# The combined node pass: three slots in each ring, and a bias row added by TensorE in place of GpSimd's bias product

## The chip, the cores and the metric

The kernel runs on one core of one Trainium2 chip. The metric is the device time of one execution in microseconds; the time of a kernel is the median of several executions. Five engines work side by side and meet at semaphores: TensorE (PE in the rows, its weight loads PEld), VectorE (DVE), ScalarE (ACT), GpSimd (POOL) and SyncE (SP), which here only issues DMAs. ScalarE issues DMAs too (ACTq).

## The reference

Four graph layers run over 50000 nodes with 128 features and 25000 edges; each adds its result to the node features and normalises every row (layernorm). The pass in question closes the third layer and opens the fourth. Of the third layer:

```python
agg = jax.ops.segment_sum(h[src], dst, num_segments=N)
conv = agg @ W * norm_dst[:, None] + b
sfeat = (nfeat @ W + b) / (in_deg + 1.0)[:, None]
out = conv + sfeat
return out + h_e                 # h_e: mean of the edge features
...
x = _layernorm(x + layer2(x, ...), axis=-1)
# the fourth layer begins with
xt = (x @ W3.T + bias).reshape(n, H, C)
alpha_src = jnp.sum(xt * a_src, axis=-1)
alpha_dst = jnp.sum(xt * a_dst, axis=-1)
```

An earlier phase has put `agg @ W * norm_dst + h_e` into the DRAM table `agg`. What is left for the pass is, per node, v = agg + x + b + (x @ W + b) / (in_deg + 1); x3 = layernorm(v); and x3 times a matrix of 136 columns (xt, and four alphas each for source and destination).

## The kernel before

**Tiling.** The 50000 nodes are 30 chunks of 13 x 128 rows and a tail of 80 rows. A chunk is a tile of 128 partitions by 13 x 128 numbers. `X2L` holds the chunk of x2n (x with one column more), `YL` that of `agg`, `VC` the sum v, `X3` the normalised rows, `O3` the 136 columns. In the rows all of these lie in one big buffer, `big`.

**Order.** Each engine goes through the chunks by `lagged(eng, one, two)`: `one` of chunk c+1, then `two` of chunk c. The loop body holds two chunks, since each ring has two slots. Nothing but semaphores ties the engines to each other. The halves are:

- SyncE loads chunk c into `X2L` and `YL` (L1622, L1623) once the transposes of the slot's last chunk are done (`d_t`) and its statistics too (`d_st`).
- GpSimd, `add` (c+1): copies 13 columns of the table 1 + 1/(in_deg+1) (L1633), adds x to `YL` (L1635), forms the bias product, bias row times these columns, as a tile of 13 x 128 (L1638), and adds it to `YL` (L1643). `scale` (c): four small operations make the layernorm's factor and offset (L730 to L736).
- TensorE, `turn` (c+1): transposes the 13 blocks of x2n in groups of 4, 4, 4, 1 (L1759) and multiplies each by W2 (L1769). The transposes of the next group are issued ahead of the products of this one. `transform` (c): the same with the rows of `X3`, in groups of 3, 3, 3, 3, 1 (L1780, L1790).
- ScalarE, `turned` (c+1): copies each group of transposes from PSUM into `HT` or `OT` in turn (L1714). `normed` (c): 13 activations write `X3` (L745), a DMA stores x3 (L1722), five copies serve the transform (L1728), and two DMAs store xt and the destination alphas (L1731, L1732).
- VectorE, `rows` (c+1): v = product * 1/(in_deg+1) + `YL` (L1685), then statistics (L717, L722). `transformed` (c): adds the transform's bias into `O3` (L1696).

`HT` and `OT` are two tiles, so ScalarE's third copy waits for the first product group, and its fourth for the second. An f32 product or transposition appears on TensorE as matmul records; a product of 128 columns is two records, a transposition one.

Of the kernel before, what the change touches and what calls it, by code (L numbers as in the profile page):

```python
# [7 lines left out]
P, D = 128, 128  # L8
# [27 lines left out]
def build(nc, x0, src, dst, ea, ew, w0, b0, w1, b1, gamma, beta, w2, b2, we, be, coef, linw, linb, asrc, adst, out):  # L36
# [8 lines left out]
    def sem(name):  # L45

        phase.append(nc.alloc_semaphore(name=name))
        return phase[-1]
# [19 lines left out]
    with ctx:  # L68
# [1308 lines left out]
        with nc.Block() as block:  # L1377
# [179 lines left out]


        DX = D + 2 * HEADS
        X2L, YL, VC, X3, O3 = areas([D + 1, D, D, D, DX])  # L1560
        at = 2 * NJ * (4 * D + 1 + DX)
# [12 lines left out]
        R1 = big[:, at + 40:at + 40 + NJ]  # L1574
        at += 60
        BT = big[:, at:at + NJ * D].rearrange("p (j f) -> p j f", f=D)
        d_w, d_p, d_m, d_ready, d_r1, d_r1b = (sem("d_" + n) for n in "w p m ready r1 r1b".split())
        d_ld, d_x2y, d_st, d_ps, d_rdy, d_x3, d_o, d_sx, d_so = (sems("dd_" + n, 2) for n in (
            "ld x2y st ps rdy x3 o sx so".split()))
        d_t, d_tc, d_z, d_v1, d_u, d_uc, d_q, d_oc = (sem("d_" + n) for n in "t tc z v1 u uc q oc".split())  # L1580
        TR, UB = (HT, OT), (5, CAR)
# [8 lines left out]

            return per * (CHUNKS if c is None else c)

        def lagged(eng, one, two):

            one(0, 0, 0)
            with eng.Fori(0, CHUNKS // 2 - 1) as i:
                for s in range(2):
                    one(2 * i + s + 1, 1 - s, i + s)
                    two(2 * i + s, s, i)
            m = CHUNKS // 2 - 1  # L1600
            one(CHUNKS - 1, 1, m)
            two(CHUNKS - 2, 0, m)
            one(None, 0, m + 1)
            two(CHUNKS - 1, 1, m)
            two(None, 0, m + 1)

        with nc.Block() as block:
            @block.sync
            def _(sp):
                with nc.allow_non_contiguous_dma(reason="short columns"):  # L1610
                    sp.dma_start(W2, w2).then_inc(d_w, 16)
                    sp.dma_start(B2, b2.partition_broadcast(P)).then_inc(d_w, 16)
                    sp.dma_start(LW, linw.rearrange("b o i -> o b i")).then_inc(d_w, 16)
                    sp.dma_start(CF, coef.partition_broadcast(P)).then_inc(d_w, 16)
                    sp.dma_start(AC[:, 0, :], asrc.rearrange("b q h c -> (q h c) b")).then_inc(d_w, 16)
                    sp.dma_start(AC[:, 1, :], adst.rearrange("b q h c -> (q h c) b")).then_inc(d_w, 16)
                    sp.dma_start(AC[:, 2, :], linb.rearrange("b o -> o b")).then_inc(d_w, 16)
                for c, s, n in chunks(sp):
                    np_, nj = size(c)
                    sp.wait_ge(d_t, before_chunk(c, QA))  # L1620
                    sp.wait_ge(d_st[s], 2 * n)
                    sp.dma_start(X2L[s][0:np_, 0:nj, :], chunk(x2n, c, D + 1)).then_inc(d_ld[s], 16)  # L1622
                    sp.dma_start(YL[s][0:np_, 0:nj, :], chunk(agg, c, D)).then_inc(d_ld[s], 16)  # L1623

            @block.gpsimd
            def _(pool):
                pool.wait_ge(d_ready, 1)

                def add(c, s, n):
                    np_, nj = size(c)  # L1630
                    y, b = YL[s][0:np_, 0:nj, :], BT[0:np_, 0:nj, :]
                    steady(pool, 32 * n + 32)
                    nc.gpsimd.tensor_copy(R1[0:np_, 0:nj], columns(nsrc, c)).then_inc(d_r1, 1)  # L1633
                    pool.wait_ge(d_ld[s], 32 * n + 32)
                    nc.gpsimd.tensor_tensor(y, y, X2L[s][0:np_, 0:nj, 0:D], ALU.add).then_inc(d_x2y[s], 1)  # L1635
                    steady(pool, 2 * n + s + 1)
                    pool.wait_ge(d_r1, 2 * n + s + 1)
                    nc.gpsimd.tensor_tensor(b, wide(B2, np_, nj), R1[0:np_, 0:nj].unsqueeze(2)  # L1638
                                            .to_broadcast([np_, nj, D]), ALU.mult).then_inc(d_r1b, 1)
                    steady(pool, 2 * n + s + 1, 2 * n + 1)  # L1640
                    pool.wait_ge(d_r1b, 2 * n + s + 1)
                    pool.wait_ge(d_x2y[s], 2 * n + 1)
                    nc.gpsimd.tensor_tensor(y, y, b, ALU.add).then_inc(d_x2y[s], 1)  # L1643

                def scale(c, s, n):
                    ln_scale(pool, c, s, n, d_st, d_ps, d_rdy)
                lagged(pool, add, scale)

            @block.vector
            def _(dve):  # L1650
                credit(d_t, QA)
                dve.wait_ge(d_w, 16 * 7)

                nc.vector.tensor_scalar(W3, LW[:, 0, :], CF[:, 0:1], None, ALU.mult)
# [4 lines left out]
                                                                    ALU.mult, ALU.add))  # L1659
                nc.vector.tensor_scalar(B3C, ones[:], A3[:, 2:3], None, ALU.mult)  # L1660
                nc.vector.tensor_copy(IDA[:, 0:D], ident[:])
                nc.vector.tensor_scalar(nsrc[:], rin[:], 1.0, None, ALU.add)
                link(dve, "dve", nc.vector.memset(IDA[:, D:DX], 0.0))
                for k in range(2):
                    for q in range(HEADS):
# [9 lines left out]
                def rows(c, s, n):  # L1675

                    np_, nj = size(c)
                    steady(dve, n, 2 * n + 2)
                    dve.wait_ge(d_x3[s], n)
                    dve.wait_ge(d_x2y[s], 2 * n + 2)  # L1680
                    for q, js in groups(c, 4):
                        dve.wait_ge(d_z, before_chunk(c, QA) + q + 1)
                        for j in js:
                            rc = rin[0:np_, NC_:NCOL] if c is None else rin[:, bass.ds(c * NJ + j, 1)]
                            ins = nc.vector.scalar_tensor_tensor(VC[s][0:np_, j, :], PS[0:np_, SUM + q % 2, j % 4, :],  # L1685
                                                                 rc, YL[s][0:np_, j, :], ALU.mult, ALU.add)
                        ins.then_inc(d_v1, 1)
                    dve.wait_ge(d_v1, before_chunk(c, QA) + len(groups(c, 4)))
                    ln_stats(dve, VC[s], c, s, n, d_st)

                def transformed(c, s, n):
                    np_, nj = size(c)
# [10 lines left out]
                lagged(dve, rows, transformed)  # L1703

            @block.scalar
            def _(act):
                def turned(c, s, n):
                    np_, nj = size(c)
                    for q, js in groups(c, 4):
                        g = before_chunk(c, QA) + q  # L1710
                        act.wait_ge(d_t, g + QA + 1)
                        if not isinstance(g, int) or g >= 2:
                            act.wait_ge(d_z, g - 1 if q else g)
                        nc.scalar.copy(TR[q % 2][:, 0:len(js), 0:np_],  # L1714
                                       PS[:, PA + q % 2, 0:len(js), 0:np_]).then_inc(d_tc, 1)

                def normed(c, s, n):
                    np_, nj = size(c)
                    act.wait_ge(d_o[s], n)
                    ln_apply(act, VC[s], X3[s], c, s, n, d_rdy, d_sx, d_x3)  # L1720
# [12 lines left out]
                lagged(act, turned, normed)  # L1733
                for s in range(2):
                    act.wait_ge(d_sx[s], 16 * (CHUNKS // 2 + 1 - s))
                    act.wait_ge(d_so[s], 32 * (CHUNKS // 2 + 1 - s))

            @block.tensor
            def _(pe):
# [14 lines left out]
                def turn(c, s, n):  # L1754
                    np_, nj = size(c)

                    def turned(q, js):
                        for j in js:
                            ins = nc.tensor.transpose(PS[:, PA + q % 2, j % 4, 0:np_], X2L[s][0:np_, j, 0:D],  # L1759
                                                      ident[0:np_, 0:np_])  # L1760
                        ins.then_inc(d_t, 1)

                    def product(q, js):
                        g = before_chunk(c, QA) + q
                        pe.wait_ge(d_tc, g + 1)
# [29 lines left out]
                lagged(pe, turn, transform)  # L1795
        end_phase()


# [282 lines left out]
```

## Time and profile before

| what | value |
|---|---|
| time, median of 3 runs | 12964.65 us (12957.32 to 13039.44) |
| the profiled execution | 12986.4 us |
| its span, first to last instruction | 12984.3 us |
| TensorE, share of the span busy | 57% |
| GpSimd, share of the span busy | 53% |
| VectorE, share of the span busy | 51% |
| ScalarE, share of the span busy | 11% |
| mean granted TensorE clock | 0.667 |

The shares are averages over some ten phases with different limits. The pass in question is one stretch, from about 11203 to 11815 us after the span's start; the rest of the program is the same in both kernels. The granted clock is the share of full speed, 1 being 2.4 GHz.

### The profile page before, as it was taken

Reading aid. Unit: us, or ns where it says so; the run is one execution under the profiler, and the core shown is the slowest. Engines: PE = TensorE matmul, PEld = TensorE weight load, DVE = VectorE, ACT = ScalarE, POOL = GpSimd, SP = SyncE. Lnnn points to the kernel's source line nnn. Section 1 sums busy time; section 2 is a strip of 40 time slices with the busy share of each in tenths; the row PEclk is TensorE's granted clock in tenths of the full one; section 3 lists DMA queues with packets and bytes.
Section 4 is the critical chain, followed back from the end, with each engine's and each line's share of the span. In section 5 each row is a group of like instructions: output and inputs, shape, how many; then the busy total and the mean of one; then the engine's idle time right before and its main releaser. Section 6 shows DMA issues by size and latency. Waiting matters only on the chain. (4 is left out here: it accounts for less than half of the span.)

```text
span 12984.3 us, 167210 instructions
## 1 busy us (share of the span) xinstructions
PE 7452.4 (57%) x38141; PEld 5749.3 (44%) x38141; DVE 6598.5 (51%) x22596; ACT 1465.3 (11%) x3077; POOL 6868.5 (53%) x6908
## 2 busy tenths in 40 slices
PE   3447666765666765656766566755656345562062
PEld 2347433654434654334644345644435334462042
DVE  5573455455555455554455554555554655452057
ACT  0032000020000020000020000200000320242004
POOL 4662555434655435555435564345654555576646
PEclk8755666677666787666786666776666667786555
DMA  3153444123443133443133442233442421363106
GB/s 114 35 173 114 81 83 82 31 72 69 83 82 76 29 82 72 81 82 64 29 91 76 82 83 52 57 70 78 84 81 40 130 82 50 103 182 76 24 19 248
DMA packets 565579, 1052.35 MB, mean 81 GB/s; under 512 B 190045, under 2 KB 271022, under 8 KB 565288
## 3 DMA queue, kind: packets, MB, share of 16 engines
q0 software_dynamic: 204800, 382.27, 19.3%
q1 hardware_dynamic: 237544, 512.94, 10.8%
q10 hardware_dynamic: 123072, 155.41, 3.6%
q14 instruction: 116, 0.95, 0.0%
q8 instruction: 47, 0.77, 0.0%
HBM read 552.56 MB, written 509.93 MB: 82 GB/s over the span
## 5 line engine op out<-in xcount | busy, mean ns | idle before, releaser
L963 POOL DMA_INDIRECT G<-tab,gidx x4800 | 4561.0, 950 | 4478.1 <-issue 2007.6
L1165 PE MATMUL PS<-G,M 128*128 128x128 f32 x9600 | 2600.4, 410 | 2312.3 <-DVE G L394 1719.5
L1165 PEld LDWEIGHTS PS<-G,M 128*128 128x128 f32 x9600 | 2074.1, 277 | 2902.0 <-DVE G L394 1925.4
L1150 PE MATMUL PS<-G,lring 128*1 128x128 f32 x9600 | 1862.4, 356 | 269.6 <-DMA G<-tab,gidx 224.3
L396 DVE SCALAR_TENSOR_TENSOR G<-G,whole,PS 1x128 f32<-1x128 f32 (+1 forms) x3900 | 1304.0, 334 | 1253.9 <-DMA big<-agg 389.4
L1110 DVE TENSOR_TENSOR Y<-PS,big 128x512 f32<-128x512 f32 x950 | 657.0, 692 | 1428.3 <-remote 1061.6
L417 DVE TENSOR_SCALAR M<-keyrow,keycol,wccol 128x128 f32 (+1 forms) x4804 | 1347.8, 359 | 26.5 <-issue 5.6
L1150 PEld LDWEIGHTS PS<-G,lring 128*1 128x1 f32 x9600 | 880.9, 102 | 962.1 <-DMA G<-tab,gidx 274.4
L1161 PE MATMUL PS<-M,G 128*128 128x128 f32 x2000 | 604.3, 400 | 612.3 <-DVE G L394 605.1
L1119 ACT COPY big<-PS 128x512 f32 x250 | 146.3, 585 | 6931.7 <-remote 6032.4
L1161 PEld LDWEIGHTS PS<-M,G 128*128 128x128 f32 x2000 | 466.2, 287 | 699.0 <-DVE G L394 664.0
L745 ACT ACTIVATE big<-big,nb,rs 128x128 f32<-128x128 f32 x1564 | 615.1, 480 | 522.0 <-POOL nb L736 429.3
L1103 DVE COPY Y<-PS 128x512 f32<-128x512 f32 x250 | 172.9, 691 | 930.1 <-remote 646.9
L396 DVE SCALAR_TENSOR_TENSOR carry<-G,whole,PS 1x128 f32<-1x128 f32 (+1 forms) x1300 | 434.5, 334 | 165.0
L394 DVE COPY G<-carry 1x128 f32<-1x128 f32 (+1 forms) x1300 | 323.4, 249 | 278.6 <-PE PS L1150 181.8
L1125 PE MATMUL PS<-ends,Y 128*128 (+1 forms) x2040 | 389.2, 261 | 0.0
L1125 PEld LDWEIGHTS PS<-ends,Y 128*128 128x128 f32 x2040 | 367.5, 225 | 0.0
L1095 DVE TENSOR_TENSOR big<-PS,bias 128x512 f32 (+1 forms) x200 | 138.1, 690 | 424.8 <-remote 409.3
L1411 POOL DMA_INDIRECT agg<-Y,sidx x200 | 199.0, 995 | 268.7 <-DVE Y L1493 218.9
L437 POOL DMA_INDIRECT G<-in_x,ridx x200 | 201.0, 1005 | 260.7 <-PE PS L568 99.8
L1530 PE MATMUL PS<-big,lring 128*1 128x128 f32 x800 | 174.5, 408 | 276.5 <-DVE big L1454 270.6
L1923 PE MATMUL PS<-ident,AL 128*100 128x128 f32 x8 | 2.0, 423 | 576.4 <-DVE AL L1869 576.4
(422 smaller groups left out, 10743.6 us busy)
## 6 DMA issues: line engine op xcount, KB each, us to landing
tab<-Y SPq DMA_DIRECT2D x1200, 256.0 KB
G<-tab,gidx POOLq DMA_INDIRECT x4800
big<-agg SPq DMA_DIRECT2D x90, 832.0 KB, 12.9
x<-big ACTq DMA_DIRECT2D x60, 832.0 KB, 3.8
big<-x SPq DMA_DIRECT2D x60, 832.0 KB, 8.9
xt_d<-big ACTq DMA_DIRECT2D x30, 858.0 KB, 6.8
x2n<-big ACTq DMA_DIRECT2D x30, 838.5 KB
big<-x2n SPq DMA_DIRECT2D x30, 838.5 KB
```

The lines of the kernel that those rows point to most:

```text
L394: nc.vector.tensor_copy(row0(j), carried).then_inc(made, 1)
L396: nc.vector.scalar_tensor_tensor(carried if jj == GR else row0(j), row0(j - 1), whole[0:1, bass.ds(tile + jj - 1, 1)], local(jj - 1), ALU. ...
L417: return nc.vector.tensor_scalar(M[:, slot, :], keyrow[:, bass.ds(t * P, P)], keycol[:, bass.ds(t, 1)], weights[:, bass.ds(t, 1)], ALU.is_ ...
L437: pool.indirect_dma_start(G[:, j, 0:D], None, x0, bass.IndirectOffsetOnAxis(ap=ridx[:, j:j + 1], axis=0)).then_inc(a_got[j], 16)
L745: ins = nc.scalar.activation(X[0:np_, j, 0:D], V[0:np_, j, :], ACT.Identity, scale=rs[0:np_, s, j:j + 1], bias=nb[0:np_, s, j:j + 1])
L963: pool.indirect_dma_start(G[:, t % RG, 0:D], None, tab_in(k), bass.IndirectOffsetOnAxis(ap=gidx[:, t:t + 1], axis=0)).then_inc(l_got[t % R ...
L1110: nc.vector.tensor_tensor(group_of(Y, q), PS[:, SUM + h, :, :], zt[:, bass.ds(tile * D, GR * D)].rearrange("p (s f) -> p s f", f=D), ALU.a ...
L1125: nc.tensor.matmul(PS[:, ACC1, 0, 0:2], Y[:, GR * h + j, :], here, start=False, stop=False, skip_group_check=True)
L1150: nc.tensor.matmul(PS[0:1, CAR, j, :], lring[:, GR * h + j:GR * h + j + 1], G[:, s, 0:D], start=True, stop=True).then_inc(l_row, 1)
L1161: ins = nc.tensor.matmul(PS[:, PA + h, j, :], G[:, s, 0:D], M[:, GR * h + j, :], start=True, stop=True)
L1165: ins = nc.tensor.matmul(PS[:, SUM + h, j, :], M[:, GR * h + j, :], G[:, s, 0:D], start=True, stop=True)
L1411: pool.indirect_dma_start(agg, bass.IndirectOffsetOnAxis(ap=sidx[:, j:j + 1], axis=0), Y[:, j, :], None, bounds_check=last_node, oob_is_er ...
```

## The change

Every ring of the pass gets three slots, and `one_ahead`, the same order with a loop body of three chunks, takes the place of `lagged`. `VC` is gone: VectorE writes v back into `YL`. A slot's loads wait for the activations that last read it (`d_x3`) in place of its statistics (`d_st`). GpSimd's copy and bias product are gone and its last addition reads the bias row itself. The part of the bias that is multiplied by 1/(in_deg+1) is now put into PSUM by TensorE: ahead of each product group one matmul of a column of ones with the bias row, repeated for each block of the group, and the products accumulate onto it.

```diff
-        X2L, YL, VC, X3, O3 = areas([D + 1, D, D, D, DX])
+        X2L, YL, X3, O3 = areas([D + 1, D, D, DX], slots=SLOTS)
...
-                for c, s, n in chunks(sp):
+                for c, s, n in chunks(sp, SLOTS):
...
-                    sp.wait_ge(d_st[s], 2 * n)
+                    sp.wait_ge(d_x3[s], n)
...
-                    nc.gpsimd.tensor_copy(R1[0:np_, 0:nj], columns(nsrc, c)).then_inc(d_r1, 1)
                     pool.wait_ge(d_ld[s], 32 * n + 32)
                     nc.gpsimd.tensor_tensor(y, y, X2L[s][0:np_, 0:nj, 0:D], ALU.add).then_inc(d_x2y[s], 1)
-                    nc.gpsimd.tensor_tensor(b, wide(B2, np_, nj), R1[0:np_, 0:nj].unsqueeze(2)
-                                            .to_broadcast([np_, nj, D]), ALU.mult).then_inc(d_r1b, 1)
...
-                    nc.gpsimd.tensor_tensor(y, y, b, ALU.add).then_inc(d_x2y[s], 1)
+                    nc.gpsimd.tensor_tensor(y, y, wide(B2, np_, nj), ALU.add).then_inc(d_x2y[s], 1)
...
-                lagged(pool, add, scale)
+                one_ahead(pool, add, scale)
...
-                credit(d_t, QA)
+                credit(d_t, 2 * QA)
...
-                nc.vector.tensor_scalar(nsrc[:], rin[:], 1.0, None, ALU.add)
...
-                            ins = nc.vector.scalar_tensor_tensor(VC[s][0:np_, j, :], PS[0:np_, SUM + q % 2, j % 4, :],
+                            ins = nc.vector.scalar_tensor_tensor(YL[s][0:np_, j, :], PS[0:np_, SUM + q % 2, j % 4, :],
...
                         pe.wait_ge(d_tc, g + 1)
                         if not isinstance(g, int) or g >= 2:
                             pe.wait_ge(d_v1, g - 1 if q else g)
+                        nc.tensor.matmul(PS[0:np_, SUM + q % 2, 0:len(js), :], ones[0:1, 0:np_],
+                                         B2[0:1, :].unsqueeze(1).to_broadcast([1, len(js), D]),
+                                         start=True, stop=False, skip_group_check=True)
                         for j in js:
                             ins = nc.tensor.matmul(PS[0:np_, SUM + q % 2, j % 4, :], TR[q % 2][:, j % 4, 0:np_], W2,
-                                                   start=True, stop=True)
+                                                   start=False, stop=True, skip_group_check=True)
```

On TensorE, in the loop body, this is the turn of one chunk before (L1759 a transposition, L1769 a product; the last column counts equal rows in a row):

```order
L1759 MATMUL PS<-ident,big 128x128 x8
L1765 ISA
L1769 MATMUL PS<-big,HT 128x128 x4
L1759 MATMUL PS<-ident,big 128x128 x4
L1765 REGISTER_ALU
L1769 MATMUL PS<-big,OT 128x128 x4
L1759 MATMUL PS<-ident,big 128x128
L1765 REGISTER_ALU
L1769 MATMUL PS<-big,HT 128x128 x4
L1765 REGISTER_ALU
L1769 MATMUL PS<-big,OT 128x128
```

And the same turn in the changed kernel (L1734 a transposition, L1743 the bias matmul, L1747 a product):

```order
L1734 MATMUL PS<-ident,big 128x128 x8
L1740 ISA
L1743 MATMUL PS<-big,ones 128x512
L1747 MATMUL PS<-big,HT 128x128 x4
L1734 MATMUL PS<-ident,big 128x128 x4
L1740 REGISTER_ALU
L1743 MATMUL PS<-big,ones 128x512
L1747 MATMUL PS<-big,OT 128x128 x4
L1734 MATMUL PS<-ident,big 128x128
L1740 REGISTER_ALU
L1743 MATMUL PS<-big,ones 128x512
L1747 MATMUL PS<-big,HT 128x128 x4
```

A bias matmul of 512 columns now stands ahead of each product group, and with it between the transposes of one group and those of the next.

On GpSimd, in the loop body, this is one chunk's `add` and the `scale` behind it, before:

```order
L1633 COPY big<-nsrc 128x13
L1635 TENSOR_TENSOR big<-big 128x1664
L154 REGISTER_ALU
L1638 TENSOR_TENSOR big<-big 128x1664
L1643 TENSOR_TENSOR big<-big 128x1664
L730 TENSOR_SCALAR rs<-mv 128x13
L731 TENSOR_SCALAR nb<-mv 128x13
```

And in the changed kernel (L1617 adds x, L1620 the bias row):

```order
L1617 TENSOR_TENSOR big<-big 128x1664
L154 ISA
L1620 TENSOR_TENSOR big<-big 128x1664
L154 REGISTER_ALU
L730 TENSOR_SCALAR rs<-mv 128x13
L731 TENSOR_SCALAR nb<-mv 128x13
```

Two of four operations on the tile remain ahead of the scale; the order of `add` and `scale` is the same.

## Rows read from the trace of the kernel before

**Rows 1.** SyncE's line of rows: fifth and thirtieth x2n load (start, duration, what).

```profile
11264.67 0.33 SPq L1622 DMA_DIRECT2D big<-x2n  x1
...
11745.03 0.33 SPq L1622 DMA_DIRECT2D big<-x2n  x1
```

**Rows 2.** Busy time by engine, 480 us: PE, PEld, DVE, ACT, POOL; clock, DMA, GB/s.

```profile
11265.00:11745.00 480.00, 329.89 (x1949) 300.87 (x1948) 245.07 (x1125) 227.16 (x549) 335.90 (x202) 0.80 0.60 180
```

**Rows 3.** GpSimd's line of rows over one chunk; in brackets idle time, and until what.

```profile
11421.35 0.22 POOL L736 TENSOR_TENSOR nb<-nb,rs 128x13 f32<-128x13 f32 x1
...
11425.25 3.39 POOL L1635 TENSOR_TENSOR big<-big 128x1664 f32<-128x1664 f32 x1 [3.52 <-DMA big<-agg]
11428.60 2.98 POOL L1638 TENSOR_TENSOR big<-big 128x1664 f32<-128x1664 f32 x1
11431.72 3.71 POOL L1643 TENSOR_TENSOR big<-big 128x1664 f32<-128x1664 f32 x1
11437.57 0.26 POOL L730 TENSOR_SCALAR rs<-mv 128x13 f32<-128x13 f32 x1 [2.15 <-DVE mv L722]
```

**Rows 4.** ScalarE's line of rows over the same chunk and the next.

```profile
11407.31 0.80 ACTq L1732 DMA_DIRECT2D ad_d<-big  x1
11408.29 0.58 ACT L1714 COPY HT<-PS 128x512 f32<-128x512 f32 x1 [3.04 <-issue]
...
11411.80 5.12 ACT L745 ACTIVATE big<-big,nb,rs 128x128 f32<-128x128 f32 x13
...
11424.92 0.94 ACTq L1732 DMA_DIRECT2D ad_d<-big  x1
11426.37 0.58 ACT L1714 COPY HT<-PS 128x512 f32<-128x512 f32 x1 [3.52 <-issue]
...
11431.55 5.11 ACT L745 ACTIVATE big<-big,nb,rs 128x128 f32<-128x128 f32 x13
```

**Rows 5.** TensorE's waits from 11265 to 11745: us in total, times, longest.

```profile
PE PS L1769 <- ACT HT L1714: 51.7, 25, 2.4
```

**Rows 6.** ScalarE's first copy and activations: first and last of 27 chunks.

```profile
11272.82 0.58 ACT L1714 COPY HT<-PS 128x512 f32<-128x512 f32 x1 [3.68 <-issue]
...
11277.99 5.11 ACT L745 ACTIVATE big<-big,nb,rs 128x128 f32<-128x128 f32 x13
...
11773.14 0.58 ACT L1714 COPY HT<-PS 128x512 f32<-128x512 f32 x1 [3.04 <-issue]
...
11776.58 5.11 ACT L745 ACTIVATE big<-big,nb,rs 128x128 f32<-128x128 f32 x13
```

**Rows 7.** TensorE's line of rows over the two chunks of rows 4.

```profile
11410.36 1.06 PE L1769 MATMUL PS<-big,OT 128*128 128x128 f32 x8
11411.26 0.27 PE L1759 MATMUL PS<-ident,big 128*128 128x128 f32 x1
...
11416.98 1.21 PE L1780 MATMUL PS<-ident,big 128*128 128x128 f32 x6 [3.68 <-ACT big L745]
11418.15 1.73 PE L1790 MATMUL PS<-big,UO 128*128 128x136 f32 x6
...
11429.22 1.92 PE L1769 MATMUL PS<-big,OT 128*128 128x128 f32 x8
...
11431.08 1.06 PE L1769 MATMUL PS<-big,HT 128*128 128x128 f32 x8
```

**Rows 8.** The first activations of the pass, on ScalarE.

```profile
11239.41 5.11 ACT L745 ACTIVATE big<-big,nb,rs 128x128 f32<-128x128 f32 x13 [4.48 <-POOL nb L736]
```

**Rows 9.** VectorE's line of rows: end of the statistics, then the transform's addition.

```profile
11417.02 0.97 DVE L722 BATCH_NORM_AGGREGATE mv<-st 128x2 f32<-128x6 f32 x13
11419.92 0.58 DVE L1696 TENSOR_TENSOR big<-PS,big 128x408 f32<-128x408 f32 x1 [1.93 <-PE PS L1790]
```

**Rows 10.** TensorE's groups by line and shape, whole span: count, busy us, mean ns.

```profile
L1165 PE MATMUL PS<-G,M 128*128 128x128 f32 x9600 | 2600.4, 410 | 2312.3 <-DVE G L394 1719.5 <-issue 575.7 <-DVE G L396 11.1
...
L1006 PE MATMUL PS<-rows,cf 4*128 4x128 f32 x800 | 179.1, 421 | 24.5 <-ACT big L1020 22.0 <-DVE rows L1276 2.5
```

More of the change, by code:

```diff
@@ L1559, in build @@
         DX = D + 2 * HEADS
-        X2L, YL, VC, X3, O3 = areas([D + 1, D, D, D, DX])
-        at = 2 * NJ * (4 * D + 1 + DX)
+        X2L, YL, X3, O3 = areas([D + 1, D, D, DX], slots=SLOTS)
+        at = SLOTS * NJ * (3 * D + 1 + DX)
         W2 = big[:, at:at + D]
@@ L1573, in build @@
         A3 = big[:, at + 32:at + 35]
[L1574 to L1578, printed above, removed]
+        d_w, d_p, d_m, d_ready = (sem("d_" + n) for n in "w p m ready".split())
+        d_ld, d_x2y, d_st, d_ps, d_rdy, d_x3, d_o, d_sx, d_so = (sems("dd_" + n, SLOTS) for n in (
             "ld x2y st ps rdy x3 o sx so".split()))
@@ L1591, in before_chunk @@
             return per * (CHUNKS if c is None else c)
[L1593 to L1605, printed above, removed]
         with nc.Block() as block:
@@ L1630, in add @@
                     np_, nj = size(c)
-                    y, b = YL[s][0:np_, 0:nj, :], BT[0:np_, 0:nj, :]
+                    y = YL[s][0:np_, 0:nj, :]
                     steady(pool, 32 * n + 32)
-                    nc.gpsimd.tensor_copy(R1[0:np_, 0:nj], columns(nsrc, c)).then_inc(d_r1, 1)
                     pool.wait_ge(d_ld[s], 32 * n + 32)
                     nc.gpsimd.tensor_tensor(y, y, X2L[s][0:np_, 0:nj, 0:D], ALU.add).then_inc(d_x2y[s], 1)
-                    steady(pool, 2 * n + s + 1)
-                    pool.wait_ge(d_r1, 2 * n + s + 1)
-                    nc.gpsimd.tensor_tensor(b, wide(B2, np_, nj), R1[0:np_, 0:nj].unsqueeze(2)
-                                            .to_broadcast([np_, nj, D]), ALU.mult).then_inc(d_r1b, 1)
-                    steady(pool, 2 * n + s + 1, 2 * n + 1)
-                    pool.wait_ge(d_r1b, 2 * n + s + 1)
+                    steady(pool, 2 * n + 1)
                     pool.wait_ge(d_x2y[s], 2 * n + 1)
-                    nc.gpsimd.tensor_tensor(y, y, b, ALU.add).then_inc(d_x2y[s], 1)
+                    nc.gpsimd.tensor_tensor(y, y, wide(B2, np_, nj), ALU.add).then_inc(d_x2y[s], 1)
                 def scale(c, s, n):
                     ln_scale(pool, c, s, n, d_st, d_ps, d_rdy)
-                lagged(pool, add, scale)
+                one_ahead(pool, add, scale)
             @block.vector
             def _(dve):
-                credit(d_t, QA)
+                credit(d_t, 2 * QA)
                 dve.wait_ge(d_w, 16 * 7)
@@ L1677, in rows @@
                     np_, nj = size(c)
-                    steady(dve, n, 2 * n + 2)
-                    dve.wait_ge(d_x3[s], n)
+                    steady(dve, 2 * n + 2)
                     dve.wait_ge(d_x2y[s], 2 * n + 2)
@@ L1688, in rows @@
                     dve.wait_ge(d_v1, before_chunk(c, QA) + len(groups(c, 4)))
-                    ln_stats(dve, VC[s], c, s, n, d_st)
+                    ln_stats(dve, YL[s], c, s, n, d_st)
                 def transformed(c, s, n):
@@ L1702, in transformed @@
                     nc.vector.memset(col[0:1, 7:8], 0.0).then_inc(d_o[s], 1)
-                lagged(dve, rows, transformed)
+                one_ahead(dve, rows, transformed)
             @block.scalar
@@ L1710, in turned @@
                         g = before_chunk(c, QA) + q
-                        act.wait_ge(d_t, g + QA + 1)
+                        act.wait_ge(d_t, g + 2 * QA + 1)
                         if not isinstance(g, int) or g >= 2:
@@ L1719, in normed @@
                     act.wait_ge(d_o[s], n)
-                    ln_apply(act, VC[s], X3[s], c, s, n, d_rdy, d_sx, d_x3)
+                    ln_apply(act, YL[s], X3[s], c, s, n, d_rdy, d_sx, d_x3)
                     act.wait_ge(d_x3[s], n + 1)
@@ L1732, in normed @@
                     act.dma_start(chunk(ad_d, c, HEADS), O3[s][0:np_, 0:nj, D + HEADS:DX]).then_inc(d_so[s], 16)
[L1733 to L1736, printed above, removed]
+                one_ahead(act, turned, normed)
+                for s in range(SLOTS):
+                    act.wait_ge(d_sx[s], 16 * (CHUNKS // SLOTS + (1 if s == 0 else 0)))
+                    act.wait_ge(d_so[s], 32 * (CHUNKS // SLOTS + (1 if s == 0 else 0)))
             @block.tensor
@@ L1794, in transform @@
                     two_steps(groups(c, 3), turned, product)
-                lagged(pe, turn, transform)
+                one_ahead(pe, turn, transform)
         end_phase()
```

## The prediction

> **What bounds the kernel now.** The change touches one pass of many, so I first look for that pass in the list of issues and then read only its stretch. SyncE issues the loads of the chunks one by one; from the fifth x2n load at 11264.67 to the thirtieth at 11745.03 lie 25 chunks [rows 1], so a chunk costs 480.36 / 25 = 19.21 us, and thirty of them some 580 of the 12984 us. A per cent of the kernel is 130 us, or 4.3 us on every chunk.
>
> Which engine sets the 19.21? GpSimd is busy longest (335.9 of 480 us [rows 2]), and it is the engine that the change relieves. But busy is not binding. Between two chunks it first stands 3.52 us for a load and later 2.15 us for VectorE's statistics [rows 3]. Whatever it hands over is not waited for either: it finishes a chunk's scale at 11421.35 + 0.22, and ScalarE, the only reader, starts the normalising activations that need it at 11431.55 [rows 3, 4], ten microseconds later. Nor is it the loads: in the list of waits of this stretch TensorE has none on a DMA; its long ones are on ScalarE [rows 5, 7].
>
> What has no gap is a loop of ScalarE and TensorE. Both run the same fixed order: first the "turn" part of the next chunk (transposes of x2n, ScalarE copies them out of PSUM, TensorE multiplies by W2), then the "transform" of this one. ScalarE's line of rows reads: first copy 11408.29, activations from 11411.80, x3 out, five more copies, the last store's issue at 11424.92 + 0.94, next first copy 11426.37 [rows 4]. Each step begins when TensorE or ScalarE finished the one before. From first copy to activations is what I call the turn stage: 3.51 us in this chunk and 5.18 in the next [rows 4]. Over 27 chunks it goes from 5.17 in the first to 3.44 in the last [rows 6], on average 4.36. The difference is the clock: the second product group, 8 records, takes 1.06 us in the short stage and 1.92 in the long one [rows 7]. The granted clock averages 0.80 over the steady stretch [rows 2], a mix of its two levels, 1.2 and 2.4 GHz.
>
> **Removed from GpSimd.** Per chunk a copy of 13 columns and the bias product go, 3.12 us from the product's start to that of the last addition (11428.60 to 11431.72 [rows 3]); the last addition stays and reads the bias row instead of a computed tile, for which I keep its 3.71 us [rows 3]. 30 times, 94 us of engine time. On the path it is worth nothing in the steady loop: GpSimd just waits 3 us longer for the same two events, whose waits come to 3.52 + 2.15 now. One place excepted, the start. There GpSimd does two whole additions before the first scale, and ScalarE's first activations wait 4.48 us for it, once [rows 8]. With two products less (6.2 us) that wait is over, or nearly, when the first chunk's statistics bind instead; these start earlier by one product, less the bias rows that TensorE now has ahead of them. Between 0 and 4.5 us; I take 2.5, near the middle.
>
> **Three slots.** Three rings instead of two let SyncE load up to three chunks ahead; the load of a chunk now waits for the activations of the chunk three earlier, in place of the statistics of the one two earlier. In the rows that is 11416.92 (11411.80 + 5.12) against 11417.99 (11417.02 + 0.97) [rows 4, 9], a microsecond earlier. What a load feeds is GpSimd's addition, which is not waited for, and transposes that come a whole chunk later. So 0 in the loop. The order of the two stages on every engine stays "next chunk first, then this one", so there is no new overlap. The loop body holds three chunks, not two: 14 back-edges become 9. A chunk behind a back-edge waits 0.51 us between the last store's issue and the first copy (11425.86 to 11426.37), one inside the body 0.18 (11408.11 to 11408.29) [rows 4]. 5 x 0.33 = 1.7 us gained. One possible loss: loads and the x3 store are now released by the same event; should that lengthen ScalarE's issue beyond the wait for transposes that follows, it is some tenths per chunk, 10 us in all. I put it at 0 and keep it for the range.
>
> **Added to TensorE.** Four matmuls per chunk, of 512, 512, 512 and 128 columns, whose result the products add onto. Each stands behind the wait for ScalarE's copy, not ahead of it, so none falls into the 2.1 us (51.7 / 25) in which TensorE waits for that copy [rows 5]. The price: a product group has the same 512 columns as one bias matmul (two records of 512 against eight of 128). At full clock its eight records take 1.06, the last one alone 0.27 as a single transpose's record shows [rows 7], so (1.06 - 0.27) / 7 = 0.113 per record and 8 x 0.113 = 0.90 us. At half clock twice, 1.80. That the bias is one row deep should lower this little: elsewhere in this kernel matmuls on 4 rows average 421 ns, those on 128 rows 410, each over the clock that it got [rows 10].
>
> Where they lie: ScalarE's third copy needs the transposes that TensorE issues behind the first product, its fourth those behind the second. So the first two bias matmuls push the turn stage by 2 x 0.90 = 1.80 us (2 x 1.80 = 3.60 at half clock). The third and fourth (0.90 + 0.23) fall into the 5.12 us of activations, in which TensorE idles anyway. VectorE gets its last group 1.1 us later relative to the activations; it had 1.93 us between the end of its statistics and the next work (11417.99 to 11419.92 [rows 9]), so that cover just holds.
>
> The Trainium skill, page "TensorE: Matmul & The Clock Gate", section "Why this matters for your kernels", says that a matmul with few rows lasts as long as one with all 128 rows; only packing several of them into the array gains. The means of [rows 10] agree. By that rule the sum stays as it is; if time went with the rows used, the four would cost next to nothing and the sum would be -4 us.
>
> Full or half clock? At the mix of the stages before (4.36 lies halfway between 3.51 and 5.18) two would cost 2.7. But in the long stage the third product group is back at 1.06 [rows 7]: the slow piece ends inside the stage, and work added behind it runs at full clock. And TensorE's idle time before the transform shrinks from 3.68 us [rows 7] to about 2.6, so I expect no more slow time than now. I take 1.80 and keep 3.60 as the upper end. Turns of chunks 2 to 29 are on the path, 28 x 1.80 = 50.4.
>
> **Sum.** 50.4 - 2.5 - 1.7 = +46 us. The profiled execution took 12986.4 us (2.1 outside its span) and would take 13032.6; the median of the three runs is 12964.65, 21.8 less, and gives 13011, 0.36% slower.
>
> **Rivals.** (a) The denser TensorE keeps its clock, and the kernel gets faster. The transform always begins slow now: its first product group takes 1.73 us for six records [rows 7], about twice what the rate above gives. If the idle time of 2.6 us no longer costs the clock, its transposes, first two product groups and the pieces between gain about 1.9 us, and the turn stage stands at 3.51 + 1.80 = 5.31 against 4.36. Net -0.95 per chunk, 28 times, with the 4.2: -31, 12934. For it: in ten of 27 chunks the 2.1 us wait for ScalarE's copy does not cost the clock (turn stage about 3.5). Against: in the other 17 it does. It decides at the point where more than half of the transforms start at full rate: then the gain passes the bias's cost. (b) GpSimd binds after all, through something that the rows don't name; then 3.1 x 30 = 94 and the back-edges' 1.7 are won: 12869. Against it the ten microseconds above. (c) The clock stays low for the longer stretch: bias 3.60, turn stage at 5.18 in place of 4.36, 4.42 x 28 = 124, less 4: 13085.
>
> **How the numbers follow.** Forecast 0.72, (a) 0.13, (b) 0.03, (c) 0.09; 0.03 for what I have not seen. The range reaches down three quarters of the way to (a), for a clock that holds in part of the chunks, and up nearly to (c): 12955 to 13080. Runs of this kernel spread from 12957 to 13039, and 1% (about what a measurement here can tell from no change) is 130 us: forecast, (a) and most of (c) lie within it. Faster by more than 1% only if something like (b) were true and more: 0.03; slower by more than 1%, beyond (c): 0.05; within: 0.92.
>
> **What would show it.** Chunk period 20.9 us in place of 19.21; turn stage near 5.3 us in short chunks; two records of about 0.43 to 0.6 us each ahead of each product group; activations still 5.1; GpSimd's waits for loads and statistics together 3 us longer or more; TensorE still without waits on DMA. A transform whose first group takes 0.85 speaks for (a), bias records of twice the length for (c), a period under 17 for (b). I am wrong at the root if the turn stage doesn't grow.

## The result and the profile after

The changed kernel takes 13111.68 us against 12973.76 us, medians of ten runs each: ratio 1.0103 [1.0074, 1.0131]. This ratio and those below are worked out from the fast runs of each kernel, so they are not the plain quotients of the medians. The forecast was 13011 us with a range up to 13080.

The first view is SyncE's line of rows: two x2n loads of the steady stretch, 25 chunks apart (start, duration, what).

```profile
11295.26 0.33 SPq L1605 DMA_DIRECT2D big<-x2n  x1
...
11875.57 0.33 SPq L1605 DMA_DIRECT2D big<-x2n  x1
```

580.31 / 25 = 23.21 us for a chunk, where [rows 1] gave 19.21 and the forecast was 20.9. The whole pass, from its first load to the first gather of the next phase, can be read from two rows, one of SyncE and one of GpSimd; the first activations of ScalarE stand between them.

```profile
11230.12 0.36 SPq L1605 DMA_DIRECT2D big<-x2n  x1
...
11265.48 5.11 ACT L745 ACTIVATE big<-big,nb,rs 128x128 f32<-128x128 f32 x13
...
11962.06 1.12 POOL L1793 DMA_INDIRECT G<-xt_d,ridx  x1 [24.12 <-DVE note L162]
```

That is 731.9 us, against 613.2 before (11207.03 to 11820.19). So 118.8 us of the difference lie inside the pass. The first load itself comes 23 us later than before, behind code that both kernels share; its time differs between the profiles anyway (last section), so I compare lengths of the pass from here on.

Busy time over 580 us of the steady stretch, with the columns of [rows 2]:

```profile
11295.00:11875.00 580.00, 516.68 (x2151) 373.79 (x2150) 244.31 (x1126) 227.62 (x551) 256.96 (x150) 0.68 0.49 150
```

TensorE's records fill 89% of the stretch instead of 69%, and yet the granted clock went down from 0.80 to 0.68. GpSimd has 257 us of work in 580 instead of 336 in 480, and nothing came of it. ScalarE's line of rows over one turn, the answer to [rows 4]:

```profile
11329.48 0.58 ACT L1689 COPY HT<-PS 128x512 f32<-128x512 f32 x1 [3.56 <-issue]
11329.96 0.59 ACT L1689 COPY OT<-PS 128x512 f32<-128x512 f32 x1
11333.87 0.58 ACT L1689 COPY HT<-PS 128x512 f32<-128x512 f32 x1 [3.32 <-PE PS L1734]
11338.09 0.27 ACT L1689 COPY OT<-PS 128x128 f32<-128x128 f32 x1 [3.64 <-PE PS L1734]
11338.28 5.11 ACT L745 ACTIVATE big<-big,nb,rs 128x128 f32<-128x128 f32 x13
```

From the first copy to the activations lie 8.80 us, where [rows 4] had 3.51 and 5.18. The third and the fourth copy each wait over 3 us for TensorE. What TensorE does in that time, through the same turn and into the transform:

```profile
11330.12 1.12 PE L1743 MATMUL PS<-big,ones 1*128 1x512 f32 x2 [2.18 <-ACT HT L1689]
11331.17 1.74 PE L1747 MATMUL PS<-big,HT 128*128 128x128 f32 x8
11332.70 1.06 PE L1734 MATMUL PS<-ident,big 128*128 128x128 f32 x4
11333.69 2.07 PE L1743 MATMUL PS<-big,ones 1*128 1x512 f32 x2
11335.69 2.08 PE L1747 MATMUL PS<-big,OT 128*128 128x128 f32 x8
11337.56 0.42 PE L1734 MATMUL PS<-ident,big 128*128 128x128 f32 x1
11337.91 2.07 PE L1743 MATMUL PS<-big,ones 1*128 1x512 f32 x2
11339.91 2.08 PE L1747 MATMUL PS<-big,HT 128*128 128x128 f32 x8
...
11343.44 1.54 PE L1758 MATMUL PS<-ident,big 128*128 128x128 f32 x6
...
11348.87 0.86 PE L1768 MATMUL PS<-big,UO 128*128 128x136 f32 x6
```

The second product group takes 2.08 us and so does the third; in [rows 7] a group took 1.06 or 1.92, and the third was back at 1.06 even in the slow turn. Here the first bias matmul still lasts 1.12 us, the clock falls behind it, and it does not come back inside the turn, although TensorE has hardly stood still. It is back only in the third product group of the transform (0.86 us). One bias matmul at half clock and most of the groups around it too: that is the 8.80.

Not every turn goes like this one. Of the 26 middle turns, 16 do (8.07 to 8.80 us), and in five the first bias matmul is slow as well (9.91 to 10.08). In the other five everything up to ScalarE's fourth copy runs at full clock, and the stage takes 5.81 to 5.83:

```profile
11448.07 1.12 PE L1743 MATMUL PS<-big,ones 1*128 1x512 f32 x2 [2.08 <-ACT HT L1689]
11449.12 1.16 PE L1747 MATMUL PS<-big,HT 128*128 128x128 f32 x8
11450.12 0.60 PE L1734 MATMUL PS<-ident,big 128*128 128x128 f32 x4
11450.65 1.12 PE L1743 MATMUL PS<-big,ones 1*128 1x512 f32 x2
11451.70 1.16 PE L1747 MATMUL PS<-big,OT 128*128 128x128 f32 x8
```

Before, a turn at full clock took 3.51 us. So two bias matmuls cost 2.30 us where the clock is full, and the rest of the longer turns is the clock.

TensorE's waits from 11295 to 11875, in the form of [rows 5]:

```profile
PE PS L1743 <- ACT HT L1689: 51.0, 25, 2.2
PE PS L1758 <- ACT big L745: 8.6, 5, 2.5
PE PS L1768 <- DVE big L1671: 2.9, 8, 0.5
```

The wait for ScalarE's copy is as it was. The idle time before the transform, 3.68 us in [rows 7], is left in five chunks only. And the transform's wait for VectorE is new, though small: 2.9 us in all.

### The profile page after: what moved, and what is told of

It is laid out like the page before. It is cut to its first block and busy times, and to the rows that moved or that the text cites. A ratio compares the mean times of both kernels' runs of the same rounds, so it can differ in the third digit from the quotient of the medians.

```text
span 13122.4 us, 167469 instructions
## 1 busy us (share of the span) xinstructions
PE 7651.9 (58%) x38383; PEld 5818.9 (44%) x38383; DVE 6598.9 (50%) x22595; ACT 1465.6 (11%) x3077; POOL 6775.8 (52%) x6846
```

## The experiments

To compare runs I divide a chunk by ScalarE's rows: the **turn** stage, from the first copy to the activations; the activations, 5.11 us in every run; the **transform** stage, from their end to the issue of the xt store; and the **tail**, up to the next first copy. Means over the 26 middle chunks, and in brackets the shortest and longest:

| run | ratio to before, 95% | pass us | period | turn | transform | tail |
|---|---|---|---|---|---|---|
| before | 1 | 613.2 | 19.21 | 4.35 [3.51, 5.18] | 7.99 [7.44, 8.54] | 1.72 |
| after | 1.0103 [1.0074, 1.0131] | 731.9 | 23.21 | 8.23 [5.81, 10.09] | 8.28 [7.72, 8.80] | 1.67 |
| e1_rows128 | 1.0037 [1.0015, 1.0059] | 654.0 | 20.66 | 5.75 [5.23, 6.92] | 8.18 [6.18, 8.79] | 1.67 |
| e2_slots_only | 1.0014 [0.9995, 1.0034] | 616.8 | 19.37 | 4.37 [3.51, 5.15] | 8.06 [7.43, 8.62] | 1.77 |
| e3_one_row_early | 0.9999 [0.9988, 1.0009] | 620.5 | 19.28 | 4.34 [3.51, 5.17] | 8.03 [7.44, 8.61] | 1.80 |
| e4_rows128_early | 0.9987 [0.9968, 1.0006] | 587.4 | 18.45 | 3.52 [3.51, 3.53] | 7.81 [6.18, 8.82] | 1.97 |
| e5_no_bias | 0.9991 [0.9969, 1.0012] | 607.6 | 19.27 | 4.41 [3.51, 5.17] | 8.01 [7.42, 8.69] | 1.75 |
| e6_rows128_filled | 0.9964 [0.9936, 0.9992] | 555.9 | 17.31 | 3.58 [3.50, 5.15] | 6.19 [6.17, 6.20] | 2.46 |
| e7_one_row_filled | 0.9972 [0.9948, 0.9997] | 584.2 | 18.28 | 3.52 [3.50, 3.54] | 7.92 [6.17, 8.83] | 1.78 |
| e8_before_filled | 0.9967 [0.9935, 0.9999] | 553.3 | 17.27 | 3.52 [3.51, 3.54] | 6.18 [6.16, 6.19] | 2.44 |

The theory after the result: matmuls of one row count for the clock much as if TensorE stood idle. The rivals: the bias matmuls are simply more work than I priced; the three slots do it.

### e1_rows128: the same matmuls with 128 rows

```diff
+        PART = big[:, at + 64:at + 64 + P]
...
+                nc.vector.memset(PART, 1.0 / P)
...
-                        nc.tensor.matmul(PS[0:np_, SUM + q % 2, 0:len(js), :], ones[0:1, 0:np_],
-                                         B2[0:1, :].unsqueeze(1).to_broadcast([1, len(js), D]),
+                        nc.tensor.matmul(PS[0:np_, SUM + q % 2, 0:len(js), :], PART[:, 0:np_],
+                                         B2.unsqueeze(1).to_broadcast([P, len(js), D]),
```

> The changed kernel with one difference: the bias matmul contracts over 128 rows (a tile of 1/128 times the bias row in all 128 partitions) where it contracted over one; columns, count and place are the same. Changed kernel: chunk period 23.2 us, turn stage about 8.5 us, 512-column bias pair 2.07 us; kernel before: 19.2 and 4.36. Theory 'rows': a matmul of one row does not hold TensorE's granted clock, one of 128 rows does. Then the 512-column pair takes about 1.1 us, the turn stage 5.3 to 6.2, the period 20 to 21, and the time is 20 to 50 us above the kernel before. Rival 'work': any four matmuls of that width between ScalarE's copies stretch the stage so that it runs at half clock. Then the period stays at 23 and the time 110 to 140 us above.

Measured: 13000.47 against 12971.48 us, period 20.66. TensorE's line of rows over one turn at full clock; 18 of the 26 middle turns are such, at 5.23 to 5.26 us:

```profile
11276.33 1.13 PE L1745 MATMUL PS<-big 128*128 128x512 f32 x2 [2.15 <-ACT HT L1691]
11277.29 1.05 PE L1749 MATMUL PS<-big,HT 128*128 128x128 f32 x8
11278.18 0.60 PE L1736 MATMUL PS<-ident,big 128*128 128x128 f32 x4
11278.62 1.03 PE L1745 MATMUL PS<-big 128*128 128x512 f32 x2
11279.49 1.05 PE L1749 MATMUL PS<-big,OT 128*128 128x128 f32 x8
```

And busy time over 400 us of its steady stretch, clock in the third column from the right:

```profile
11300.00:11700.00 400.00, 295.53 (x1664) 247.51 (x1662) 192.31 (x886) 178.72 (x433) 197.76 (x115) 0.84 0.61 165
```

Same number, columns and place; the second product group takes 1.05 us, as it does (at most 1.09) even in the eight slower turns (6.89 to 6.92), where the changed kernel has 2.08 in 21 of 26. The clock is 0.84 instead of 0.68. Nothing else in the loop was touched, so one row in place of 128 costs 8.23 - 5.75 = 2.48 us of a turn.

Not all of that is the clock. Between turns at full clock there are already 5.81 - 5.23 = 0.58 us: by the rows, each step from one-row to 128-row work or back takes 0.09 to 0.18 us longer (a bias matmul to its products 1.05 us against 0.87 or 0.96, products to the next transposes 1.00 against 0.89). Why, no run tried. The turn's growth of 3.88 us splits so: 5.81 - 3.51 = 2.30 are work at full clock. The other 1.58 are the clock: the mean lies 2.42 above the turn at full clock, where it lay 4.35 - 3.51 = 0.84 above it before, and with 128 rows lies 0.52. The rival that the work was underpriced holds for 0.50 us of a turn (2.30 against 1.80) and for no more.

### e2_slots_only: three slots, GpSimd keeps the bias product

```diff
-                        nc.tensor.matmul(PS[0:np_, SUM + q % 2, 0:len(js), :], ones[0:1, 0:np_],
-                                         B2[0:1, :].unsqueeze(1).to_broadcast([1, len(js), D]),
-                                         start=True, stop=False, skip_group_check=True)
...
+                    nc.gpsimd.tensor_tensor(b, wide(B2, np_, nj), R1[0:np_, 0:nj].unsqueeze(2)
+                                            .to_broadcast([np_, nj, D]), ALU.mult).then_inc(d_r1b, 1)
...
-                    nc.gpsimd.tensor_tensor(y, y, wide(B2, np_, nj), ALU.add).then_inc(d_x2y[s], 1)
+                    nc.gpsimd.tensor_tensor(y, y, b, ALU.add).then_inc(d_x2y[s], 1)
```

> Only one half of the change: three slots, the loop body of three chunks and the sum written back into YL, with GpSimd's bias product kept and no bias matmul. Theories 'rows' and 'work': the half has no cost, period 19.2 us, time within 10 us of the kernel before (back-edges give 1.7 us). Rival 'slots': the loads that now start together with the x3 store disturb ScalarE's issues or the stage order; then a good part of the 4.0 us per chunk shows here, period 20 or more, time 25 us or more above.

Measured: 12965.36 against 12971.48 us, the ratio's interval holds 1; period 19.37, every stage within 0.07 us of before. The slots neither cost nor give anything that shows, and that rival falls too.

### e3_one_row_early: the first two one-row matmuls in the wait for ScalarE's copy

```diff
                     def product(q, js):
                         g = before_chunk(c, QA) + q
+                        if q == 0:
+                            for k, r in groups(c, 4)[0:2]:
+                                bias_row(k, r)
                         pe.wait_ge(d_tc, g + 1)
+                        if q >= 2:
+                            bias_row(q, js)
```

> The changed kernel with the first two bias matmuls of a chunk (one row each) moved ahead of the wait for ScalarE's first copy, into the 2.1 us in which TensorE waits; the other two stay. Theory 'rows': they now run while the clock falls, both at about 2.0 us or one at 1.1 and one at 2.0, so 1 to 2 us stick out of the gap, and the products behind run at half clock: turn stage 6 to 7.5 us, period 21 to 22.5, time 60 to 110 us above the kernel before. Rival 'work': the same total work in the gap, much the same numbers; this run measures the place, and beside the next run the rows at this place.

This expectation missed: 12962.1 against 12971.48 us, no change that shows. TensorE's line of rows shows where the two matmuls went:

```profile
11404.14 1.99 PE L1742 MATMUL PS<-big,ones 1*128 1x512 f32 x4
11406.63 1.23 PE L1755 MATMUL PS<-big,HT 128*128 128x128 f32 x8 [0.50 <-ACT HT L1689]
11407.66 1.06 PE L1734 MATMUL PS<-ident,big 128*128 128x128 f32 x4
11408.51 1.92 PE L1755 MATMUL PS<-big,OT 128*128 128x128 f32 x8
```

Their 1.99 us fit into the wait, with 0.50 us to spare, so their work is free. And the turn stage is 4.34 us, with the same shortest and longest as before: for the clock the turn went on as if TensorE still stood idle there. I had reckoned that the two matmuls would stick out of the wait and leave the products behind them at half clock; the turn is no worse and no better than with TensorE idle there.

### e4_rows128_early: the same place, 128 rows

The edits of e1 and e3 together.

> Both: 128 rows, and the first two bias matmuls ahead of the wait for ScalarE's first copy. Theory 'rows': two at about 0.9 us fit into the gap of 2.1 us, and the clock no longer falls there: turn stage 3.5 to 3.9 us in nearly all chunks against 4.36 on average before, period 18.2 to 18.7, time 15 to 35 us below the kernel before. Rival 'work': 2 x 1.8 us at half clock, 1.5 us stick out, turn stage 6 to 7, period 21 to 22, time 50 to 90 us above.

Measured: 12938.52 against 12971.48 us. The ratio's interval still holds 1, but the pass is 25.8 us shorter than before and the turn stage stands at 3.51 to 3.53 in every chunk. TensorE's line of rows in the answering place:

```profile
11412.60 1.89 PE L1744 MATMUL PS<-big 128*128 128x512 f32 x4
11415.12 1.16 PE L1757 MATMUL PS<-big,HT 128*128 128x128 f32 x8 [0.64 <-ACT HT L1691]
11416.55 1.06 PE L1757 MATMUL PS<-big,OT 128*128 128x128 f32 x8
...
11423.16 1.54 PE L1768 MATMUL PS<-ident,big 128*128 128x128 f32 x6 [3.02 <-ACT big L745]
```

The four records last nearly as long as in e3 (1.89 and 1.99 us), but the product group behind the next transposes takes 1.06 us instead of 1.92. One row against 128 in the same place, at nearly the same length: the clock of what follows is the difference. In the turn it is the whole of it, since e3's turns at full clock take 3.51 us too. The transform, behind 3.02 us of idling, still begins slow (1.54 us for six transposes).

### e5_no_bias: the price of the bias matmuls as a whole

```diff
-                        nc.tensor.matmul(PS[0:np_, SUM + q % 2, 0:len(js), :], ones[0:1, 0:np_],
-                                         B2[0:1, :].unsqueeze(1).to_broadcast([1, len(js), D]),
-                                         start=True, stop=False, skip_group_check=True)
...
-                                                   start=False, stop=True, skip_group_check=True)
+                                                   start=True, stop=True)
```

> The changed kernel without its bias matmuls: the share of the bias that is divided by in_deg + 1 is left out, products start their PSUM bank themselves. What stays of the change is three slots and GpSimd's shorter work. Measured so far, from the first load of the pass to the first gather of the next phase: before 613 us, changed 732, three slots alone 617; period 19.21, 23.21, 19.37. If GpSimd is off the path, its relief is worth only the start: period 19.2 to 19.4, pass 609 to 617 us. If GpSimd's work does bind, or slows VectorE beside it, the period falls to 18.5 or less and the pass to 595 or less.

Measured: 12962.78 against 12964.39 us, period 19.27. GpSimd is rid of its product and nobody does it, and still the loop is as long as before: what GpSimd lost was worth nothing there. The pass, 607.6 us, is a little shorter than expected, by what the start gained.

### e6_rows128_filled: the wait before the transform filled as well

```diff
+                    for _ in range(2):
+                        nc.tensor.matmul(PS[:, UB[0], :, :], PART, B2.unsqueeze(1).to_broadcast([P, 4, D]),
+                                         start=True, stop=True, skip_group_check=True)
                     pe.wait_ge(d_x3[s], n + 1)
```

This stands on top of e4; nobody reads what the two matmuls write.

> The run with 128 bias rows and the first two ahead of the wait (pass 587 us, period 18.45, turn stage 3.52, transform stage 7.81), with two matmuls of 128 rows and 512 columns more per chunk, whose result nobody reads, issued ahead of TensorE's wait for the activations. Theory 'rows': about 1.8 of the 2.5 to 3 us gap is then filled with work that holds the clock, the transform starts at full rate: transform stage near 6.2 us (the shortest seen so far), period 16.8 to 17.2, pass 540 to 555, time 60 to 85 us below the kernel before. Rival: the transform's slow start has another cause (it comes with the store and the loads that begin at the same moment); then the stage stays at 7.8 and the period at 18.4, or longer if the fill sticks out.

Measured: 12906.3 against 12964.39 us, ratio 0.9964 [0.9936, 0.9992], period 17.31. TensorE's line of rows around the transform, and the busy time over 350 us:

```profile
11402.51 1.89 PE L1782 MATMUL PS<-big 128*128 128x512 f32 x4
11405.70 0.88 PE L1768 MATMUL PS<-ident,big 128*128 128x128 f32 x6 [1.29 <-ACT big L745]
11406.88 0.97 PE L1778 MATMUL PS<-big,UO 128*128 128x136 f32 x6 [0.30 <-ACT UO L1705]
```

```profile
11350.00:11700.00 350.00, 295.58 (x1830) 219.61 (x1829) 201.44 (x932) 185.70 (x453) 203.50 (x123) 1.00 0.73 195
```

The six transposes take 0.88 us instead of 1.54 and the first product group 0.97 instead of the 1.73 of [rows 7]; the transform stage is 6.17 to 6.20 us in all 26 chunks, and the clock is 1.00. This version is faster than the kernel before, by 0.4%. Period and pass are a little above what was expected (17.2 and 555). Part of the gain comes back in the tail: the store of the destination alphas, 0.94 us of issue in [rows 4], now takes ScalarE longer.

```profile
11412.38 1.54 ACTq L1709 DMA_DIRECT2D ad_d<-big  x1
```

Over the 26 chunks the tail is 2.46 us in place of 1.72. Why the issue is longer no run here tried.

The Trainium skill, page "TensorE: Matmul & The Clock Gate", section "Part 1: The HAM clock gate (the "warmup" mystery)", says that the gate follows how busy TensorE has been lately. By the records' busy time alone, after's loop, 89% busy, should have had the better clock than this one, 296 of 350 us or 84%; it had 0.68 against 1.00. Here the measurement decides: what the records call busy is not all that the gate goes by.

### e7_one_row_filled: the same fill with one row

```diff
-                        nc.tensor.matmul(PS[:, UB[0], :, :], PART, B2.unsqueeze(1).to_broadcast([P, 4, D]),
+                        nc.tensor.matmul(PS[:, UB[0], :, :], ones[0:1, :], B2[0:1, :].unsqueeze(1).to_broadcast([1, 4, D]),
```

> The same, the two matmuls nobody reads on one row in place of 128. Theory 'rows': one row counts as idle for the clock, so the transform starts slow as without them: stage 7.8 to 8.1, period 18.3 to 18.8, pass 583 to 600. Rival (any matmul in the gap holds the clock): stage near 6.2, period 17, as in the run with 128 rows.

Measured: 12933.34 against 12964.39 us, ratio 0.9972 [0.9948, 0.9997], period 18.28. TensorE's line of rows in the same place:

```profile
11429.31 1.99 PE L1782 MATMUL PS<-big,ones 1*128 1x512 f32 x4
11432.41 1.54 PE L1768 MATMUL PS<-ident,big 128*128 128x128 f32 x6 [1.11 <-ACT big L745]
11433.88 1.73 PE L1778 MATMUL PS<-big,UO 128*128 128x136 f32 x6
```

TensorE idles 1.11 us ahead of the transform, less than in e6, and the transform still starts at half rate, 1.54 and 1.73 us. One of 26 transforms is short; the stage's mean of 7.92 is close to that of e4, 7.81. The whole times of e6 and e7 lie too near each other to tell apart (their intervals overlap); the stage and the pass, 584.2 against 555.9 us, do tell.

### e8_before_filled: the kernel before, with both waits filled

```diff
+                        if q == 0 and c is not None:
...
+                            for k in range(2):
+                                nc.tensor.matmul(PS[:, SUM + k, :, :], ident[:], B2.unsqueeze(1).to_broadcast([P, 4, D]),
+                                                 start=True, stop=True, skip_group_check=True)
                         pe.wait_ge(d_tc, g + 1)
...
+                    for _ in range(3):
+                        nc.tensor.matmul(PS[:, UB[0], :, :], ident[:], B2.unsqueeze(1).to_broadcast([P, 4, D]),
+                                         start=True, stop=True, skip_group_check=True)
                     pe.wait_ge(d_x3[s], n + 1)
```

> The kernel before, two slots and GpSimd's bias product, with matmuls of 128 rows and 512 columns whose result nobody reads: two ahead of the wait for ScalarE's first copy, three ahead of the wait for the activations. If the gain of the filled run is the clock alone, it shows here too: period 16.8 to 17.4, pass 545 to 560. If the slots or GpSimd's relief become worth something once the loop is that short, this run is slower than the filled one by 0.3 us a chunk or more.

Measured: 12907.45 against 12964.39 us, ratio 0.9967 [0.9935, 0.9999], period 17.27. Its busy time over 350 us:

```profile
11350.00:11700.00 350.00, 292.97 (x1750) 212.75 (x1748) 192.39 (x871) 180.57 (x442) 250.01 (x158) 1.00 0.69 192
```

Two slots, GpSimd with all its products (250 of 350 us), no bias row on TensorE, and the clock is again 1.00 and the pass 553.3 us against 555.9. The filling is like e6's and not the same: two matmuls in the first wait, where e6 has its first two bias matmuls, and three in the second, where e6 has two. So the clock accounts for e6's gain. What the change adds to it does not show, even in a loop shorter by a tenth.

## Why the prediction was wrong

**What bounds the loop: right.** ScalarE and TensorE still release one another without a gap. GpSimd's relief is worth nothing in the loop (e5: 19.27), and GpSimd just waits longer, for the statistics and for the load, as its rows show:

```profile
11323.30 0.26 POOL L730 TENSOR_SCALAR rs<-mv 128x13 f32<-128x13 f32 x1 [12.50 <-DVE mv L722]
...
11329.01 3.42 POOL L1617 TENSOR_TENSOR big<-big 128x1664 f32<-128x1664 f32 x1 [2.31 <-DMA big<-agg]
```

14.81 us of waiting against 3.52 + 2.15 in [rows 3]. Rival (b) is out.

**Three slots: right,** 0 in the loop (e2). The 1.7 us for fewer back-edges don't show: e2's pass is 3.6 us longer than before, not shorter.

**The price of a bias matmul at full clock: right for 128 rows, too low for one.** 0.90 us was worked out, 1.80 for the two of a turn. With 128 rows the two cost 5.23 - 3.51 = 1.72 us at full clock (e1), with one row 2.30. The Trainium skill, page "TensorE: Matmul & The Clock Gate", section "Why this matters for your kernels", says that a matmul of 32 rows lasts as long as one of 128; the first pair of a turn agrees, 1.12 us with one row and 1.13 with 128, and the second pair nearly, 1.12 and 1.03 (e1). The rest of the difference between 2.30 and 1.72 lies at the steps from one-row to 128-row work and back. With 128 rows the kernel comes out near the forecast: e1 is 1.0037 [1.0015, 1.0059], and +46 us on 12986 is 1.0035. That is partly luck: its turn grew by 1.40 and not 1.80, namely 1.72 of work less 0.32 of clock.

**The step that failed is "Full or half clock?", with its "I take 1.80" and "I expect no more slow time than now".** I argued that the slow piece ends inside the stage, as in [rows 7], and that shorter idling could only help the clock. The first was read from one turn, and the trace of before holds against it: in 13 of the 17 long turns of [rows 6] the third product group is still partly slow, 1.33 to 1.67 us, as here:

```profile
11296.77 1.60 PE L1769 MATMUL PS<-big,HT 128*128 128x128 f32 x8
```

And both arguments took a bias matmul for work like any other. With one row it is not: in 21 of 26 turns the clock fell to half within the first product group or earlier, the second bias matmul cost 2.07 us, and the groups around it lost their full rate too. The turn grew by 3.88 us instead of 1.80, 2.30 of it work and 1.58 the clock. Over 28 turns that is 64 and 44 us of the 118.8, where the forecast had 50.4 and nothing. The idle time before the transform did shrink, further than the 2.6 us I gave, since the turn ends so late; the clock did not come back for that.

**Rival (c) came nearest,** the clock staying low. It gave 120 us, and the pass grew by 118.8: by somewhat less in the turn (3.88 a chunk where it has 4.42), made up for by 0.29 in the transform and 3 us at the start. That the two nearly meet is in part luck, since (c) has every turn at 8.78 us, and they range from 5.81 to 10.08. Its 13085 is still 27 us under the measured median: 9 since the kernel before has 12973.76 over ten runs, and the rest is within the spread of the code ahead of the pass. I had given it 0.09 and cut the range 5 us below it. **Rival (a)**, the transform at full rate, came about only in e6 and e8, where matmuls of 128 rows fill both waits.

**The start: missed.** I took 2.5 us of gain. From the first load to the first activations it was 32.38 us before (11207.03 to 11239.41, [rows 8]); without any bias product it is 27.41 in e5, 5.0 us less; but in the changed kernel 35.36. There the bias matmuls of the first two turns run at half clock, 2.07 us a pair; with 128 rows the same matmuls leave 27.52 (e1).

**VectorE's cover: missed, at a small price.** I wrote that the 1.93 us of [rows 9] would just hold. VectorE's rows show the statistics' end and the next addition of the transform without a gap:

```profile
11322.17 0.97 DVE L722 BATCH_NORM_AGGREGATE mv<-st 128x2 f32<-128x6 f32 x13
11323.05 0.55 DVE L1671 TENSOR_TENSOR big<-PS,big 128x408 f32<-128x408 f32 x1
```

The third and fourth bias matmul stand ahead of VectorE's last group, at half clock in most turns; they used the cover up, and TensorE waited for VectorE eight times, 2.9 us in 25 chunks.

What stays open: the runs tell one row from 128 and try nothing between, and they don't tell whether it is the rows themselves or something that goes with them. Nor do they tell why the steps between one-row and 128-row work take longer at full clock.

## What to carry to other kernels

Ask of every matmul that is added not only how long it lasts but what it does to the clock of the matmuls behind it, and if a sum mixes full and half clock, price the change at both before choosing. Where a bias row has to go into PSUM and the columns are paid for anyway, spread it over 128 rows (1/128 each) and issue it ahead of a wait instead of behind it: same product, no longer, period 18.45 against 23.21 here. And where a loop's stages show two lengths that differ only by the clock, full-height matmuls with no reader in the waits may gain more than taking work off an engine that nobody waits for (19.21 to 17.27).

## What the runs showed of the hardware

Matmuls of one row took no less time than those of 128, and left the clock about where idling leaves it: 0.77 in e3, near before's 0.80, against 0.89 in e4, and 0.88 in e7 against 1.00 in e6, each pair with the same matmuls in the same places. These are the windows of e3 and of e4, 400 us each:

```profile
11300.00:11700.00 400.00, 356.96 (x1788) 278.23 (x1789) 202.35 (x933) 186.97 (x451) 213.21 (x126) 0.77 0.70 182
```

```profile
11300.00:11700.00 400.00, 316.40 (x1868) 257.87 (x1867) 213.75 (x975) 198.17 (x480) 223.51 (x128) 0.89 0.74 188
```

TensorE's records are busy 357 us in e3 and 316 in e4, with more chunks done in the latter: the engine with more busy time has the lower clock.

The phases ahead of the pass are the same code in all ten kernels, but the pass's first load comes between 11154.98 us (e8) and 11230.12 (after) in the ten profiles. That spread of 75 us is more than most of these experiments move, which is why the pass and its stages, and not one execution's whole time, carry the comparisons.
